# Node products of a graph network: biases added by TensorE, read-out moved to ScalarE and batched on VectorE

## The chip, the cores and the metric

One Trainium2 chip, one core of it. The metric is the device time of one execution in microseconds (us). The kernel is written by hand, with semaphores: each engine runs its own list of instructions in the order in which the code issues them, and waits on counters that others raise. The engines are TensorE (PE, matrix products into PSUM), VectorE (DVE), ScalarE (ACT), GpSimd (POOL, here the issuer of indirect DMAs) and SyncE (SP, the issuer of plain DMAs).

## The reference, cut to what matters

Four graph layers run one after the other over 12500 nodes with 64 features and 212500 edges; each is followed by a residual and a layer norm. The change is about the node work of layer three (a GIN layer with a batch norm) and layer four (a transformer layer).

```
# layer three, node part: h = (x + sum over in-edges of x[src]) @ W + b
#   batch norm over nodes, relu;  x = layernorm(x + h)
# layer four, node part before the edges (in the same stage of the kernel):
q       = (x @ Wq + bq).reshape(N, 4, 16)
q       = q * (1.0 / sqrt(16))
msg_src = x @ W_src + b_src
msg_dst = x @ W_dst                      # no bias
...
# layer four, node part after the edges:
out = attn.reshape(N, 64) @ W_proj + b_proj
x   = layernorm(x + out)
```

## The kernel before

The kernel is a chain of phases with a barrier between them: for each layer an edge phase (about 2000 us and more), a short carry phase, and a node phase. Two node phases are touched: `batchnorm_phase` (called stage three here) and `result_phase` (stage four). In the trace their tiles are named `nodes_...`, as are those of the node phases of layers one and two.

The 12544 padded nodes lie as 128 partitions x 98 blocks of 64 features. Two blocks make a pair, 49 pairs in all. A phase goes over the pairs in eight parts: `FALLING` is 8, 8, 8, 8, 7, 5, 3, 2 pairs, `RISING` is 2, 3, 5, 7, 8, 8, 8, 8.

`NodeProduct` multiplies the nodes by a weight. For each part PE transposes the pairs (line 1052), ACT copies the transposes to SBUF (`xt`, line 1072), and PE multiplies one pair at a time (line 1063) into one of four PSUM banks, pair k into bank k % 4; from the fifth pair on it waits until the bank's last reader is done (`s_done`). The reader is DVE, which calls `finish` for each pair. With `w3` the product is 384 columns wide for a pair, with `w` it is 128.

Stage three has two halves. In the first, POOL gathers the 98 blocks of edge sums (`gather_nodes`, line 967), and each part becomes y = (x + sum) @ W + b: DVE adds b at line 1565, a pair at a time. Then come the statistics of the batch norm. In the second half (`RISING`) DVE, for part p, applies batch norm, relu and residual (lines 1656 to 1658) and the layer norm (`Norm`: lines 1006 to 1016 on DVE, squares and roots on ACT at 1026 and 1029). After that it takes part p - 1: for each pair it adds the biases `b3` while it reads PSUM (lines 1569 and 1570), then it scales q (line 1665), multiplies by `bk` and sums over heads (1666, 1667), which raises `s_tab`. On `s_tab` SP stores three tables and POOL scatters the part, one indirect DMA for a block (`scatter_nodes`, line 977), 98 in all. The transformer's edge phase starts behind the barrier at the end.

Stage four gathers 98 blocks on POOL (line 967, `FALLING`). DVE, for part p, divides by the softmax sums (lines 2045 to 2053), which gives PE its y, and then takes part p - 1: it reads the products, adds `b` pair by pair into `tmp` (line 2004), adds `tmp` to x (line 2058) and normalizes. SP stores the result. ACT's order in a part is the copy of the transposes, then the norm.

In both phases DVE calls the helper `step`, which makes it wait for the instruction just issued before it issues the next.

## Time and profile before

| | |
|---|---|
| median of 3 runs | 9139.42 us (9138.31 to 9139.63) |
| the profiled execution, its own time | 9146.56 us |
| span of the profiled execution | 9144.8 us |
| busy: POOL, DVE, PE, ACT | 74%, 54%, 34%, 9% of the span |
| stage three, its first gather to its last scatter | 6558 to 6856 us |
| stage four, its first gather to its last DVE instruction | 8981 to 9142 us |

A page of the profile gives busy shares over the whole span. The two stages that the change touches are 298 and 161 us long, so nothing of them can be read off a share of 9145 us; they are read from the timeline, instruction by instruction. A row of the timeline that begins with a start time holds one or several equal instructions of one engine; the time in brackets is how long the engine sat idle before it, and after the arrow what it waited for.

### The profile page before, as it was taken

To read this page: it belongs to the slowest core of one execution; us is meant where nothing else is said; L and a number is where in the kernel's file an instruction comes from. 1 tells how busy PE (TensorE), PEld (TensorE's weight loads), DVE (VectorE), ACT (ScalarE), POOL (GpSimd) and SP (SyncE) were. 2 spreads that over 40 slices of the span, in tenths; PEclk is the share of its full clock that TensorE was granted. 3 is DMA by queue.
4 is the path that set the end of the run, shared out by engine and by line. 5 is a ranking of instruction groups with operands and counts; after the bars stand their busy time and mean duration, and the time that the engine had idled before them with its cause. 6 is when DMAs were issued, how large, how long until landed. Compare 5 with 4: busy or idle time off the path is not lost. (4 is left out here: it accounts for less than half of the span.)

```text
span 9144.8 us, 109090 instructions
## 1 busy us (share of the span) xinstructions
PE 3137.9 (34%) x14959; PEld 2023.2 (22%) x14959; DVE 4900.7 (54%) x13990; ACT 862.1 (9%) x1699; POOL 6736.4 (74%) x7064
## 2 busy tenths in 40 slices
PE   5532221001000000000055455445045666666662
PEld 4422111001000000000021111111024445554541
DVE  9999665223224242423612121122258999999985
ACT  5300000000000000000122222112010000000001
POOL 7777777777777777777577777777767777777774
PEclk9999999996555555555566766666566777777675
DMA  1234444451233332232234333433234433434431
GB/s 49 69 129 127 112 112 112 121 196 60 50 71 71 71 71 70 72 71 65 98 92 127 112 111 110 119 106 106 78 92 154 143 128 129 154 125 142 143 125 56
DMA packets 414920, 949.33 MB, mean 104 GB/s; under 512 B 190883, under 2 KB 213074, under 8 KB 386847
## 3 DMA queue, kind: packets, MB, share of 16 engines
q0 software_dynamic: 225760, 239.45, 11.9%
q1 hardware_dynamic: 96675, 359.11, 11.9%
q10 hardware_dynamic: 91806, 344.51, 11.1%
q14 instruction: 594, 4.87, 0.2%
q8 instruction: 85, 1.39, 0.1%
HBM read 503.73 MB, written 438.76 MB: 103 GB/s over the span
## 5 line engine op out<-in xcount | busy, mean ns | idle before, releaser
L726 POOL DMA_INDIRECT edges_rows<-table,edges_idx x1632 | 1541.3, 944 | 507.5 <-issue 497.4
L341 POOL DMA_INDIRECT edges_rows<-x,edges_src x1608 | 1517.3, 944 | 518.5 <-issue 490.4
L1267 POOL DMA_INDIRECT edges_rows<-table,edges_src x1602 | 1515.9, 946 | 489.4 <-issue 488.8
L341 POOL DMA_INDIRECT first_rows<-table,first_src x1301 | 1250.2, 961 | 396.9 <-issue 396.6
L354 DVE TENSOR_TENSOR_SCAN edges_rows<-edges_keep,edges_last,edges_rows 128x64 f32<-128x64 f32 x1536 | 373.9, 324 | 1462.4 <-DMA edges_rows<-x,edges_src 1462.4
L820 DVE TENSOR_TENSOR_SCAN edges_at<-edges_factors,edges_at 128x64 f32<-128x64 f32 x3432 | 844.4, 325 | 0.0
L1362 PE MATMUL edges_score<-edges_w_edge,edges_attr 128*128 128x32 f32 x416 | 93.9, 402 | 1927.5 <-DMA edges_attr<-in_e 1927.5
L162 PE MATMUL first_count<-first_oh_lo,first_oh_hi 128*98 128x128 bf16 x3328 | 404.3, 315 | 787.1 <-DVE first_oh_lo L136 787.1
L1970 PE MATMUL edges_turned<-g_ident,edges_rows 128*128 128x128 f32 x1664 | 508.9, 397 | 398.6 <-DMA edges_rows<-table,edges_idx 311.7
L354 DVE TENSOR_TENSOR_SCAN first_rows<-first_flags,first_last,first_rows 128x64 f32<-128x64 f32 x1536 | 373.8, 325 | 500.9 <-issue 183.0
L1525 PE MATMUL edges_pre<-edges_hid,edges_fc 128*128 128x512 f32 x416 | 363.7, 971 | 776.5 <-ACT edges_hid L1479 776.1
L1299 DVE TENSOR_TENSOR edges_delta<-edges_rows,edges_at 128x256 f32<-128x256 f32 x26 | 11.1, 428 | 1088.9 <-issue 1011.3
L162 PEld LDWEIGHTS first_count<-first_oh_lo,first_oh_hi 128*98 128x98 bf16 x3328 | 360.5, 202 | 830.9 <-DVE first_oh_lo L136 830.9
L1985 PE MATMUL edges_keys<-edges_w_kv,edges_weight 128*128 128x128 f32 x1664 | 413.3, 337 | 338.2 <-DVE edges_weight L1868 332.2
L1362 PEld LDWEIGHTS edges_score<-edges_w_edge,edges_attr 128*128 128x128 f32 x416 | 90.6, 331 | 1931.1 <-DMA edges_attr<-in_e 1808.7
L1973 PE MATMUL edges_turned<-g_ident,edges_at 128*64 128x128 f32 x3328 | 460.3, 365 | 0.0
L1970 PEld LDWEIGHTS edges_turned<-g_ident,edges_rows 128*128 128x128 f32 x1664 | 325.6, 245 | 574.5 <-DMA edges_rows<-table,edges_idx 327.9
L820 DVE TENSOR_TENSOR_SCAN edges_run<-edges_factors,edges_run 128x64 f32<-128x64 f32 x1728 | 428.3, 325 | 0.0
L820 DVE TENSOR_TENSOR_SCAN edges_run<-edges_falls,edges_run,edges_rows 128x64 f32<-128x64 f32 x1664 | 411.6, 327 | 0.9
L136 DVE TENSOR_TENSOR first_oh_lo<-first_iota,first_flags 128x1408 bf16<-128x1408 bf16 (+1 forms) x208 | 404.5, 1945 | 0.0
L1985 PEld LDWEIGHTS edges_keys<-edges_w_kv,edges_weight 128*128 128x128 f32 x1664 | 316.2, 237 | 383.9 <-DVE edges_weight L1868 344.2
L1531 PE MATMUL edges_pre<-edges_hid,edges_fc 128*128 128x512 f32 x416 | 362.2, 971 | 90.6 <-ACT edges_hid L1485 90.6
(309 smaller groups left out, 6105.3 us busy)
## 6 DMA issues: line engine op xcount, KB each, us to landing
run_softmax<-edges_run SPq DMA_DIRECT2D x52, 2304.0 KB
at_dst<-first_zeros ACTq DMA_DIRECT2D x26, 4224.0 KB
edges_at<-at_dst ACTq DMA_DIRECT2D x26, 4224.0 KB
edges_rows<-table SPq DMA_DIRECT2D x4096, 0.3 KB
edges_rows<-table SPq DMA_DIRECT2D x4096, 0.2 KB
edges_rows<-x SPq DMA_DIRECT2D x3968, 0.2 KB
edges_rows<-table ACTq DMA_DIRECT2D x3840, 0.3 KB
edges_attr<-in_e ACTq DMA_DIRECT2D x26, 2048.0 KB
```

Source lines behind the costliest of these rows:

```text
L136: nc.vector.tensor_tensor(hist["oh_lo"][:, s, 0:own, :], hist["iota"][:, :].unsqueeze(1).to_broadcast([P, own, P]), bc(lo, P), ALU.is_equa ...
L162: last = nc.tensor.matmul(hist["count"][0:HI, c0:c0 + P], hist["oh_hi"][:, s, u, :], hist["oh_lo"][:, s, u, :], start=False, stop=False, s ...
L341: pool.indirect_dma_start(out=rows[:, k, u, :], out_offset=None, in_=table, in_offset=bass.IndirectOffsetOnAxis(ap=src[:, ch * STEP + u:ch ...
L354: last = nc.vector.tensor_tensor_scan(out=line, data0=keep, data1=line, initial=last_row[:, (ch - 1) % 2, f:f + 1] if ch else 0.0, op0=ALU ...
L726: pool.indirect_dma_start(out=rows[:, slot, u, 0:width], out_offset=None, in_=table, in_offset=bass.IndirectOffsetOnAxis(ap=idx[:, slot, u ...
L820: return nc.vector.tensor_tensor_scan(out=flat[:, ds(f + rw, STEP, rw)], data0=keep, data1=dflat[:, ds(df, STEP, dw)], initial=flat[:, ds( ...
L1267: pool.indirect_dma_start(out=rows[:, k, u, :], out_offset=None, in_=dram["table1"], in_offset=bass.IndirectOffsetOnAxis(ap=src[:, ch * ST ...
L1525: nc.tensor.matmul(pre[1][:, r % 2, :], w[1][:, :], hid[0][:, r % 2, :], start=True, stop=True).then_inc(s_mm[1], 1)
L1531: nc.tensor.matmul(pre[2][:, r % 2, :], w[2][:, :], hid[1][:, r % 2, :], start=True, stop=True).then_inc(s_mm[2], 1)
L1970: nc.tensor.matmul(out, rows[:, h, j:j + 2, :].rearrange("p a f -> p (a f)"), g["ident"][:, :], start=True, stop=False, skip_group_check=True)
L1973: last = nc.tensor.matmul(out[a * FEAT:(a + 1) * FEAT, :], at[:, h, 1 + j + a, FEAT:2 * FEAT], g["ident"][:, :], start=False, stop=a == 1, ...
L1985: last = nc.tensor.matmul(bank[:, i % 2, k * P:(k + 1) * P], weight[:, h, 4 * i + k, :], w_kv[:, part * P:(part + 1) * P], start=True, sto ...
```

## The change

`NodeProduct` gets a `bias`. If it is given, PE follows each pair's product with a second matmul into the same columns of PSUM, which accumulates: a stationary operand of one row of ones and the bias row, repeated for both blocks. It also gets units: where four pairs fit in a bank (a product of 128 columns), up to four pairs share one bank and are read by one call of `finish`; the 384 columns of `w3` and the 144 of layer one stay at one pair. The reader's loop is now `read`, on any engine, and the wait for all of a part is `ready`.

- Stage three, second half: PE adds `b3`; ACT reads the products from PSUM with two copies a pair; DVE only waits for them. The scaling of q by 0.25 is gone from the parts: DVE scales the q columns of `w3` and `b3` once, at the start of the stage, and PE waits for that before the second half.
- Stage three, first half: DVE still adds b, but for up to four pairs at once.
- Stage four: PE adds `b`; DVE adds the products of up to four pairs at once from PSUM to x, without `tmp`.

```diff
@@ -1034,14 +1034,23 @@
-    def __init__(self, nc, m, g, name, x, w, width, finish, banks=None, parts=FALLING):
-        self.nc, self.g, self.x, self.w, self.width, self.finish = nc, g, x, w, width, finish
+    def __init__(self, nc, m, g, name, x, w, width, finish, banks=None, parts=FALLING, bias=None):
+        self.nc, self.g, self.x, self.w, self.width, self.finish, self.bias = nc, g, x, w, width, finish, bias
         self.turned, self.out, self.xt = banks or (m.ps("turned", [P, 2, 512]), m.ps("out", [P, 4, 512]),
...
                        for k, count in ((0, (len(pairs) + 1) // 2), ((len(pairs) + 1) // 2, len(pairs) // 2))]
+
+        self.units = [(k + i, min(self.per_bank, count - i)) for k, count in self.groups for i in range(0, count, self.per_bank)]
+
+    @property
+    def per_bank(self):
+        return 4 if 8 * self.width <= 512 else 1
+
+    def units_of(self, pairs):
+        return [(u, first, count) for u, (first, count) in enumerate(self.units) if pairs.start <= first < pairs.stop]
     def pe(self, pe, part):
@@ -1056,12 +1065,18 @@
             k0, count = self.groups[n]
-            for k in range(count):
-                pair = k0 + k
-                if pair >= 4:
-                    pe.wait_ge(self.s_done, pair - 3)
-                self.nc.tensor.matmul(self.out[:, pair % 4, 0:2 * self.width], self.xt[:, n % 2, k, :],
-                                      self.w[:, :], start=True, stop=True).then_inc(self.s_mm, 1)
+            for u, first, held in self.units_of(range(k0, k0 + count)):
+                if u >= 4:
+                    pe.wait_ge(self.s_done, u - 3)
+                for k in range(held):
+                    out = self.out[:, u % 4, 2 * self.width * k:2 * self.width * (k + 1)]
+                    last = self.nc.tensor.matmul(out, self.xt[:, n % 2, first - k0 + k, :], self.w[:, :],
+                                                 start=True, stop=self.bias is None)
+                    if self.bias is not None:
+                        last = self.nc.tensor.matmul(out, self.g["ones"][0:1, :],
+                                                     self.bias[0:1, :].unsqueeze(1).to_broadcast([1, 2, self.width]),
+                                                     start=False, stop=True)
+                    last.then_inc(self.s_mm, 1)
     def act(self, act, part):
@@ -1073,12 +1088,17 @@
                                       ACT.Copy).then_inc(self.s_xt, 1)
-    def dve(self, dve, part):
-        for pair in self.pairs[part]:
-            dve.wait_ge(self.s_mm, pair + 1)
-            self.finish(pair, self.out[:, pair % 4, 0:2 * self.width].rearrange("p (b f) -> p b f", b=2)
+    def read(self, engine, part):
+
+
+        for u, first, count in self.units_of(self.pairs[part]):
+            engine.wait_ge(self.s_mm, first + count)
+            self.finish(slice(2 * first, 2 * (first + count)),
+                        self.out[:, u % 4, 0:2 * self.width * count].rearrange("p (b f) -> p b f", f=self.width)
                         ).then_inc(self.s_done, 1)
-        dve.wait_ge(self.s_done, self.pairs[part].stop)
+
+    def ready(self, engine, part):
+        engine.wait_ge(self.s_done, self.units_of(self.pairs[part])[-1][0] + 1)
 def node_view(ap):
@@ -1559,17 +1580,17 @@
             m.sem(n) for n in ("sum", "first", "y", "total", "shift", "mean", "square", "bstd", "tab", "spread"))
+        s_scaled = m.sem("scaled")
         norm = Norm(nc, m, g, "n", x, y, stat, RISING)
...
         prod = NodeProduct(nc, m, g, "y", acc, w, FEAT,
-                           lambda k, ps: nc.vector.tensor_tensor(y[:, 2 * k:2 * k + 2, :], ps, over_blocks(b, 2), ALU.add))
-
-        def finish(k, ps):
-            bias = b3[:, :].unsqueeze(1).to_broadcast([P, 2, 3 * FEAT])
-            nc.vector.tensor_tensor(tab[:, 2 * k:2 * k + 2, 0:2 * FEAT], ps[:, :, 0:2 * FEAT], bias[:, :, 0:2 * FEAT], ALU.add)
-            return nc.vector.tensor_tensor(tab[:, 2 * k:2 * k + 2, QROW:QALL], ps[:, :, 2 * FEAT:], bias[:, :, 2 * FEAT:], ALU.add)
-
-        prod3 = NodeProduct(nc, m, g, "q", x, w3, 3 * FEAT, finish, (prod.turned, prod.out, prod.xt), RISING)
+                           lambda bl, ps: nc.vector.tensor_tensor(y[:, bl, :], ps, over_blocks(b, size_of(bl)), ALU.add))
+
+        def finish(bl, ps):
+            nc.scalar.activation(tab[:, bl, 0:2 * FEAT], ps[:, :, 0:2 * FEAT], ACT.Copy)
+            return nc.scalar.activation(tab[:, bl, QROW:QALL], ps[:, :, 2 * FEAT:], ACT.Copy)
+
+        prod3 = NodeProduct(nc, m, g, "q", x, w3, 3 * FEAT, finish, (prod.turned, prod.out, prod.xt), RISING, b3)
         starts = sorted({b for bl in FALLING for half in halves(bl) for b in (half.start, REAL)})
@@ -1613,6 +1634,8 @@
             dve.wait_ge(s_in, 128)
+            for both in (w3[:, :].rearrange("p (a f) -> p a f", a=2)[:, :, 0:FEAT], b3[:, 0:FEAT]):
+                nc.vector.tensor_scalar(both, both, float(HDIM) ** -0.5, None, ALU.mult).then_inc(s_scaled, 1)
             for part in range(PARTS + 1):
@@ -1620,7 +1643,8 @@
                 if part >= 1:
-                    prod.dve(dve, part - 1)
+                    prod.read(dve, part - 1)
+                    prod.ready(dve, part - 1)
                 if part == 1:
@@ -1658,11 +1682,10 @@
                 if part >= 1:
-                    prod3.dve(dve, part - 1)
+                    prod3.ready(dve, part - 1)
                     bl = blocks_of(part - 1, RISING)
                     q, tmp = tab[:, bl, 0:FEAT], acc[:, bl, :]
-                    step(nc.vector.tensor_scalar(q, q, float(HDIM) ** -0.5, None, ALU.mult))
                     step(nc.vector.tensor_tensor(tmp, q, over_blocks(bk, size_of(bl)), ALU.mult))
@@ -1678,9 +1701,13 @@
             nc.scalar.activation(std[:, :], std[:, :], ACT.Sqrt, bias=g["eps"][:, :]).then_inc(s_bstd, 1)
-            for part in range(PARTS):
-                norm.act(act, part)
-                prod3.act(act, part)
+            for part in range(PARTS + 1):
+                if part < PARTS:
+                    norm.act(act, part)
+                if part >= 1:
+                    prod3.read(act, part - 1)
+                if part < PARTS:
+                    prod3.act(act, part)
         @block.tensor
@@ -1702,6 +1729,7 @@
             squares.then_inc(s_tot, 1)
+            pe.wait_ge(s_scaled, 2)
             for part in range(PARTS):
@@ -2001,7 +2029,7 @@
         prod = NodeProduct(nc, m, g, "", y, w, FEAT,
-                           lambda k, ps: nc.vector.tensor_tensor(tmp[:, 2 * k:2 * k + 2, :], ps, over_blocks(b, 2), ALU.add))
+                           lambda bl, ps: nc.vector.tensor_tensor(x[:, bl, :], x[:, bl, :], ps, ALU.add), bias=b)
         block = stack.enter_context(nc.Block(no_gpsimd_drain=True))
@@ -2052,10 +2080,8 @@
                 if part >= 1:
-                    prod.dve(dve, part - 1)
-                    bl = blocks_of(part - 1)
-                    xp = x[:, bl, :]
-                    step(nc.vector.tensor_tensor(xp, xp, tmp[:, bl, :], ALU.add))
+                    prod.read(dve, part - 1)
+                    prod.ready(dve, part - 1)
                     norm.dve(dve, step, part - 1, s_x)
@@ -2066,6 +2092,7 @@
         def _(pe):
+            pe.wait_ge(s_in, 64)
             for part in range(PARTS):
```

On ACT, in the second half of stage three, around parts 1 to 3 (3, 5 and 7 pairs). `nodes_xt` is the copy of the transposes, `nodes_tab` the table that is stored and scattered. Before:

```order
L1072 ACTIVATE nodes_xt<-nodes_turned 128x256
L1072 ACTIVATE nodes_xt<-nodes_turned 128x128
L1026 ACTIVATE nodes_y<-nodes_x 128x320 x2
L1029 ACTIVATE nodes_stat<-nodes_stat,g_eps 128x5 x2
L1072 ACTIVATE nodes_xt<-nodes_turned 128x384
L1072 ACTIVATE nodes_xt<-nodes_turned 128x256
```

The same place in the changed kernel:

```order
L1087 ACTIVATE nodes_xt<-nodes_turned 128x256
L1087 ACTIVATE nodes_xt<-nodes_turned 128x128
L1026 ACTIVATE nodes_y<-nodes_x 128x320 x2
L1029 ACTIVATE nodes_stat<-nodes_stat,g_eps 128x5 x2
L1590 ACTIVATE nodes_tab<-nodes_out 128x2x128
L1591 ACTIVATE nodes_tab<-nodes_out 128x2x64
L1590 ACTIVATE nodes_tab<-nodes_out 128x2x128
L1591 ACTIVATE nodes_tab<-nodes_out 128x2x64
L1590 ACTIVATE nodes_tab<-nodes_out 128x2x128
L1591 ACTIVATE nodes_tab<-nodes_out 128x2x64
L1087 ACTIVATE nodes_xt<-nodes_turned 128x384
L1087 ACTIVATE nodes_xt<-nodes_turned 128x256
```

The reads of a part stand behind the norm of the next one and ahead of the copies of its transposes.

On DVE, in stage four, part 3 (8 pairs) behind the preparation of part 4. Before:

```order
L2053 TENSOR_TENSOR nodes_y<-nodes_y,nodes_tmp 128x896
L2004 TENSOR_TENSOR nodes_tmp<-nodes_out,nodes_b 128x128 x8
L2058 TENSOR_TENSOR nodes_x<-nodes_x,nodes_tmp 128x1024
L1006 TENSOR_REDUCE nodes_stat<-nodes_x 128x8
L1007 TENSOR_SCALAR nodes_stat<-nodes_stat 128x8
```

The same place in the changed kernel:

```order
L2081 TENSOR_TENSOR nodes_y<-nodes_y,nodes_tmp 128x896
L2032 TENSOR_TENSOR nodes_x<-nodes_x,nodes_out 128x512 x2
L1006 TENSOR_REDUCE nodes_stat<-nodes_x 128x8
L1007 TENSOR_SCALAR nodes_stat<-nodes_stat 128x8
```

Eight additions of 128 columns and one of 1024 have become two of 512.

## Rows read from the trace of the kernel before

**Rows 1.** The page's first line: the span.

```profile
span 9144.8 us, 109090 instructions
```

**Rows 2.** Timeline of POOL, scatters of stage three: start us, us, engine, what [idle <-releaser].

```profile
6753.49 1.69 POOL L977 DMA_INDIRECT at_dst<-nodes_tab,g_firstrow  x1 [4.75 <-DVE nodes_tab L1667]
...
6773.58 0.96 POOL L977 DMA_INDIRECT at_dst<-nodes_tab,g_firstrow  x1 [0.32 <-issue]
...
6855.23 0.96 POOL L977 DMA_INDIRECT at_dst<-nodes_tab,g_firstrow  x1 [0.30 <-issue]
```

**Rows 3.** Waits of SP's queue, 6690 to 6872: waited for, us in total, times, longest.

```profile
SPq L1547 <- PEq L1547: 23.7, 1, 23.7
```

**Rows 4.** Timeline of DVE, second half of stage three: part 6, then part 5's read-out.

```profile
6772.34 1.22 DVE L1656 TENSOR_TENSOR nodes_y<-nodes_y,nodes_std 128x1024 f32<-128x1024 f32 x1
...
6782.39 0.41 DVE L1569 TENSOR_TENSOR nodes_tab<-nodes_out,nodes_b 128x256 f32<-128x256 f32 x1
...
6782.92 0.41 DVE L1569 TENSOR_TENSOR nodes_tab<-nodes_out,nodes_b 128x256 f32<-128x256 f32 x1
...
6789.08 0.69 DVE L1665 TENSOR_SCALAR nodes_tab<-nodes_tab 128x1024 f32<-128x1024 f32 x1
...
6792.20 1.22 DVE L1656 TENSOR_TENSOR nodes_y<-nodes_y,nodes_std 128x1024 f32<-128x1024 f32 x1
```

**Rows 5.** Timeline of PE: last four pairs of part 5, first four of part 6.

```profile
6783.15 5.23 PE L1063 MATMUL nodes_out<-nodes_w,nodes_xt 128*128 128x384 f32 x8 [10.66 <-DVE nodes_tab L1570]
...
6789.51 2.85 PE L1063 MATMUL nodes_out<-nodes_w,nodes_xt 128*128 128x384 f32 x8 [0.25 <-ACT nodes_xt L1072]
```

**Rows 6.** Windows: us, busy PE PEld DVE ACT POOL (x), granted PE clock, DMA share, GB/s.

```profile
9106.00:9120.00 14.00, 5.24 (x23) 4.58 (x23) 12.68 (x31) 2.36 (x6) 9.22 (x9) 0.50 0.23 62
6773.00:6793.00 20.00, 8.96 (x24) 5.00 (x24) 17.48 (x35) 2.91 (x6) 15.42 (x16) 0.74 0.64 157
```

**Rows 7.** Timeline of ACT: 256 columns, two of 128 back to back, a root.

```profile
6691.88 0.42 ACT L1678 ACTIVATE nodes_acc<-nodes_y 128x256 f32<-128x256 f32 x1 [0.61 <-DVEq L1635]
...
6702.48 0.49 ACT L1072 ACTIVATE nodes_xt<-nodes_turned 128x128 f32<-128x128 f32 x2 [1.16 <-PE nodes_turned L1052]
...
6780.71 0.30 ACT L1029 ACTIVATE nodes_stat<-nodes_stat,g_eps 128x8 f32<-128x8 f32 x1 [0.49 <-DVE nodes_stat L1011]
```

**Rows 8.** Timeline of stage four: gathers on POOL, and the DVE instruction that needs them.

```profile
9088.07 0.95 POOL L967 DMA_INDIRECT nodes_acc<-run_softmax,g_lastrow  x1 [0.30 <-issue]
...
9090.65 0.19 DVE L2045 TENSOR_SCALAR nodes_inv<-nodes_acc 128x56 f32<-128x56 f32 x1 [4.26 <-DMA nodes_acc<-run_softmax,g_lastrow]
...
9102.66 1.24 POOL L967 DMA_INDIRECT nodes_acc<-run_softmax,g_lastrow  x1 [0.30 <-issue]
...
9106.18 0.22 DVE L2045 TENSOR_SCALAR nodes_inv<-nodes_acc 128x40 f32<-128x40 f32 x1
```

**Rows 9.** Timeline of DVE in stage four: each read-out's first row, and the norm's behind it.

```profile
9095.84 0.87 DVE L2004 TENSOR_TENSOR nodes_tmp<-nodes_out,nodes_b 128x128 f32<-128x128 f32 x4
...
9099.93 0.69 DVE L1006 TENSOR_REDUCE nodes_stat<-nodes_x 128x8 f32<-128x512 f32 x1
...
9110.34 0.87 DVE L2004 TENSOR_TENSOR nodes_tmp<-nodes_out,nodes_b 128x128 f32<-128x128 f32 x4
...
9113.88 0.62 DVE L1006 TENSOR_REDUCE nodes_stat<-nodes_x 128x7 f32<-128x448 f32 x1
...
9122.71 0.87 DVE L2004 TENSOR_TENSOR nodes_tmp<-nodes_out,nodes_b 128x128 f32<-128x128 f32 x4
...
9125.06 0.49 DVE L1006 TENSOR_REDUCE nodes_stat<-nodes_x 128x5 f32<-128x320 f32 x1
```

**Rows 10.** Timeline of PE in stage four, parts 5 and 7.

```profile
9118.86 2.08 PE L1063 MATMUL nodes_out<-nodes_w,nodes_xt 128*128 128x128 f32 x8 [5.40 <-ACT nodes_xt L1072]
...
9136.65 1.23 PE L1063 MATMUL nodes_out<-nodes_w,nodes_xt 128*128 128x128 f32 x4 [3.61 <-ACT nodes_xt L1072]
```

**Rows 11.** Timeline of DVE in the next phase: 512 columns with one operand in PSUM.

```profile
6919.97 0.69 DVE L1868 TENSOR_TENSOR edges_weight<-edges_turned,edges_weight 128x512 f32<-128x512 f32 x1
```

More of the change, by code:

```diff
@@ L1112, in first_nodes_phase @@
         prod = NodeProduct(nc, m, g, "", x, w, ATT,
-                           lambda k, ps: nc.vector.tensor_copy(tab[:, 2 * k:2 * k + 2, :], ps))
+                           lambda bl, ps: nc.vector.tensor_copy(tab[:, bl, :], ps))
         block = stack.enter_context(nc.Block(no_gpsimd_drain=True))
@@ L2054, in _ @@
                 if part >= 1:
-                    prod.dve(dve, part - 1)
-                    bl = blocks_of(part - 1)
-                    xp = x[:, bl, :]
-                    step(nc.vector.tensor_tensor(xp, xp, tmp[:, bl, :], ALU.add))
+                    prod.read(dve, part - 1)
+                    prod.ready(dve, part - 1)
                     norm.dve(dve, step, part - 1, s_x)
```

## The prediction

> **What bounds the kernel now.** I read the page first: the span is 9144.8 us [rows 1], and the work touched is two node phases of 298 and 161 us. So the question is not which engine is busiest over the whole, but which wait ends last in each of them, and for that I read the timelines of POOL, DVE, PE and ACT there.
>
> In the second half of stage three POOL ends last. From 6753.49 (part 3, where it had waited for DVE's table) to its last scatter at 6855.23 it never waits again [rows 2]: 78 scatters in 102.7 us, 1.32 each. SP waits 23.7 us at the barrier for the others, so its stores don't set the end [rows 3]. The end is therefore the moment at which part 3 is ready, plus 78 scatters, as long as later parts stay ahead of POOL. They are not far ahead: part 4's scatters start at 6773.58 [rows 2], and its table was ready when DVE went on at 6772.34 [rows 4], 1.2 us earlier. DVE is the bound up to part 3, and nearly one behind it.
>
> In stage four POOL's gathers bound the parts up to part 4: DVE idles 4.26 us until 9090.65 [rows 8]. From there to the end DVE is busy with the last parts, and a microsecond off its list is one off the end, with one catch: part 5's last gather starts at 9102.66 [rows 8]. Part 4's needed 9090.65 - 9088.07 = 2.58 us from start to use, so part 5 can't be used before about 9105.4 (2.58, and 0.2 for the longer gather). DVE takes it at 9106.18 now. Of what part 3's read-out saves, only 0.8 us counts.
>
> **The change, part by part.** Stage three, second half. The row at 6782.39 and the one at 6782.92 show that DVE reads a pair in 0.53 us [rows 4]. Eight pairs would be 4.2, and took 6.69 (to 6789.08); the other 2.4 are mostly waits for PE, which from the fifth pair on needs a free bank: four pairs took it 5.23 us there, 1.31 a pair, and 2.85 at 6789.51, 0.71 a pair [rows 5]. The granted clock was 0.74 over this stretch [rows 6], so these are its two levels, 1.2 and 2.4 GHz, nearly unmixed. Behind the reads stands the scaling, 0.69 + 0.04. The change takes reads and scaling from DVE, and puts a wait for ACT there.
>
> ACT reads a pair in two copies. It took 0.42 us for 256 columns and 0.49 for two copies of 128 back to back [rows 7], so a pair is 0.55 to 0.67 us, DVE's price or a little more. The Trainium skill ("ScalarE: Activation LUTs", rules for kernel authors) sends simple arithmetic to VectorE; by its cost line (186 ns + 0.833 ns a column, neighbours overlapping by 93 ns) my estimate for a pair is 0.51 us, so here the move would cost nothing in itself, and the rows agree nearly.
>
> The bias product is in no row. Its stationary operand has one row, but 128 columns like all others, and it streams the same 384 columns in the same type. The nearest row is the product itself: I take the same price, 2.6 us a pair at the low clock and 1.4 at the high one for both. From below it is bounded by nothing, from above by half as much again, if its weight load isn't hidden. The Trainium skill ("TensorE: Matmul & The Clock Gate", what each phase is for) says that a load takes its time from the columns, not the rows; by that the full price holds.
>
> Now the parts. Parts 0 to 2 have 10 pairs: DVE loses 10 x 0.53 = 5.3 us and 1.0 of scaling. Instead it waits for ACT, 10 x 0.55 to 0.67, less the lead that ACT has. In part 6 its last root ends at 6781.01 [rows 7], 1.4 us before DVE is done with the norm (6782.39); in the small parts 0.5 to 1.0, together 2.2. So 3.3 to 4.5 are waited, and 1.8 to 3.0 gained; I take 2.5. All but one of these pairs fit in the four banks ahead of the reader, so PE's doubled work is mostly under cover of DVE's preparation and norm, 10.05 us in a large part (6772.34 to 6782.39).
>
> In a part of 8 pairs that cover is used up. ACT frees the first bank at 6781.0 + 0.6; PE then needs four pairs, 5.7 us at the high clock or 10.5 at the low one; ACT's last read 0.6. DVE goes on at 6787.9 or 6792.7, where it now goes on at 6789.81: 1.9 earlier or 2.9 later, even at 7.6 us for the four pairs. For part 3, with three pairs behind the bank limit, 2.0 earlier to 1.6 later. PE works 8.96 of 20 us there now [rows 6]; it will be busy most of the time, and in the rows the second burst, close behind other work, is the fast one. So I take mostly the high clock: 0.8 gained in part 3, and parts 4 to 6 even, within their lead. Some scatters that coincide with DVE's scaling are longer than the usual 0.96 us, which could give another 1. Stage three: 2.5 + 0.8 + 0.2 = **3.5 us gained**. The two scalings of w3 and b3 run while DVE waits for the first gathers; they cost nothing there, and would cost 0.5 if they did not. The first half has gathers as its bound, and its last parts are one or two pairs to a unit: 0, within 0.3.
>
> Stage four. Part 3's read-out with the addition to x takes 9099.93 - 9095.84 = 4.09 us; two additions of 512 columns with an operand in PSUM are 2 x 0.69, less 0.09 of overlap [rows 11], 1.3. That is 2.8 saved, of which 0.8 counts. Part 4: 9113.88 - 9110.34 = 3.54 becomes 1.2, 2.3 saved. Part 5: 9125.06 - 9122.71 = 2.35 becomes 1.0, 1.4 saved [rows 9]. Part 6 in proportion 0.6. On PE a pair takes 0.52 us (2.08 for four) [rows 10] at the low clock, 0.50 [rows 6], and will take 1.04: part 5's five pairs then end at 9118.86 + 5.2 = 9124.1, after DVE wants the second unit at 9123.2 (9122.71 and an addition of 384 columns, about 0.5), a loss of 0.9; part 7's two pairs stand uncovered at 9136.65, 1.0 more on PE, 0.5 of it regained by the dropped addition. Sum 0.8 + 2.3 + 1.4 + 0.6 = 5.1, less 0 (high clock) to 1.5 (low): **4.3 gained**, bounds 3.6 and 5.1.
>
> Together 7.8 us. The sum is made against the profiled span, 9144.8 (its execution took 9146.56), which lies 5.4 above the median of the runs, 9139.42; I take the difference off the median: **9131.6 us**.
>
> **The rivals.** *PE becomes the bound.* If the clock stays at 1.2 GHz, a part of 8 pairs keeps PE for 8 x (2.6 + 0.24 of transposes) + 0.6 = 23.4 us, against 19.86 for DVE's round (6792.20 - 6772.34). Four such parts after part 3 at 6752.6 end at 6846, and 16 scatters of 1.26 follow: 6866, 10 later than now. With stage four's 3.6 gained the kernel is slower by 6: 9146. It decides from 7.6 us for four pairs on. For it speaks that PE is at 1.2 GHz after each long pause now; against it, that the pauses vanish. The Trainium skill (same page, the clock gate) has it that the low clock is the resting state and that activity releases it, which would weaken this rival. Chance 0.12.
>
> *A dear bias product.* If the one-row operand or the repeated bias row made it three times as long as the product, four pairs of 384 would take 11 us and more at the high clock, and each part of 8 pairs about 12 more on PE (23 to 24 us at the high clock, over 40 at the low one): 20 to 80 us slower, about 9175. Nothing in the rows speaks for it. Chance 0.03.
>
> *All covered.* The high clock throughout and ACT at 0.55: 5 us at part 3, 1.5 on POOL, 5.1 in stage four: 9128. Chance 0.17.
>
> *The time goes back to the waits.* ACT's reads or PE eat what DVE saves in stage three (0), and stage four gives 3.6: 9136. Chance 0.18.
>
> **How the numbers follow.** My case, 9129 to 9134, has 0.45; 0.05 is left for what none of these names. With the two beside it 0.8 lies between 9126 and 9138; the runs shown differ by 1.3 us, and code that moved may shift long phases by a few more, so I give 9124 to 9143, which takes in the milder half of the first rival. A measurement of this kernel tells about 0.2%, 18 us, from no change. All cases but the second stay within that: faster by more 0.03, within 0.93, slower by more 0.04.
>
> **What would show it.** Right: in stage three the scatters of part 3 start 3 to 4 us earlier against the stage's start, and run on without a wait; DVE has a wait of some 5 us for ACT in each part of 8 pairs; PE's share there doubles and its clock rises towards 0.9. In stage four part 5 waits for its gather, briefly, and DVE's additions of 512 columns are 0.6 to 0.7 us each; the time from the use of part 4's gather (9090.65 now) to the end falls by about 4. Wrong: POOL waits for a table behind part 3, a bias row longer than its product, or a difference outside these two stages, which I can't foresee, and which would outweigh both.

## The result, and the profile after

The changed kernel takes **9170.58 us** (median of 7 runs, 9161.11 to 9177.85), the kernel before in the same session 9139.63 us (7 runs, 9136.5 to 9142.8): ratio 1.0031, 95% interval 1.0021 to 1.0041. It is 31 us slower. The forecast was 9131.6 us, 9124 to 9143. The profiled execution has a span of 9167.9 us, against 9144.8 [rows 1].

To see where the time went, I cut each trace at three instructions of POOL: the first gather of stage three, the first indirect DMA behind its barrier (`edges_start<-quer`), and the first gather of stage four.

| us | before | after |
|---|---|---|
| stage three | 6558.16 to 6859.13: 300.97 | 6556.54 to 6883.49: 326.95 |
| the edge phase between | 2122.09 | 2118.49 |
| stage four, to the end | 8981.22 to 9144.8: 163.6 | 9001.98 to 9167.9: 165.9 |

Stage three carries 26.0 us of the loss, stage four 2.3. The two spans are 23.1 us apart, because the edge phase was 3.6 shorter and the start of stage three 1.6 earlier in the one profile after. The edge phase has the same code in both; over all profiles of this study it was 2115 to 2124, which is the scatter that a single profile has. The stages are compared by the profiles, the whole kernel by the medians.

POOL's timeline in stage three of the changed kernel (start us, us, engine, line, what, idle before and its releaser) shows the first scatter of each part from part 3 on, and the first indirect DMA behind the barrier:

```profile
6754.69 1.69 POOL L977 DMA_INDIRECT at_dst<-nodes_tab,g_firstrow  x1 [7.76 <-DVE nodes_tab L1690]
...
6779.57 1.68 POOL L977 DMA_INDIRECT at_dst<-nodes_tab,g_firstrow  x1 [6.14 <-DVE nodes_tab L1690]
...
6806.60 1.68 POOL L977 DMA_INDIRECT at_dst<-nodes_tab,g_firstrow  x1 [5.76 <-DVE nodes_tab L1690]
...
6833.62 0.96 POOL L977 DMA_INDIRECT at_dst<-nodes_tab,g_firstrow  x1 [5.75 <-DVE nodes_tab L1690]
...
6860.65 0.96 POOL L977 DMA_INDIRECT at_dst<-nodes_tab,g_firstrow  x1 [7.13 <-DVE nodes_tab L1690]
...
6883.49 0.98 POOL L1827 DMA_INDIRECT edges_start<-quer,g_dst  x1 [2.95 <-PEq L1977]
```

In [rows 2] no scatter behind part 3's first waited. Now POOL waits 5.8 to 7.8 us for each part's table, and from part 4 on the parts follow one another every 27.03 us (6779.57, 6806.60, 6833.62, 6860.65). DVE is the engine named, but it waits itself. From its timeline, the first instruction behind the read-out of parts 4 and 5, and from ACT's timeline, copies of part 4: the first pair's two, then the first copy of the second, the fifth and the sixth pair:

```profile
6776.82 1.23 DVE L1689 TENSOR_TENSOR nodes_acc<-nodes_tab,nodes_bk 128x1024 f32<-128x1024 f32 x1 [12.39 <-ACT nodes_tab L1591]
...
6803.84 1.23 DVE L1689 TENSOR_TENSOR nodes_acc<-nodes_tab,nodes_bk 128x1024 f32<-128x1024 f32 x1 [14.54 <-ACT nodes_tab L1591]
```

```profile
6762.87 0.36 ACT L1590 ACTIVATE nodes_tab<-nodes_out 128x256 f32<-128x256 f32 x1
6763.13 0.27 ACT L1591 ACTIVATE nodes_tab<-nodes_out 128x128 f32<-128x128 f32 x1
6763.29 0.38 ACT L1590 ACTIVATE nodes_tab<-nodes_out 128x256 f32<-128x256 f32 x1
...
6766.77 0.38 ACT L1590 ACTIVATE nodes_tab<-nodes_out 128x256 f32<-128x256 f32 x1 [2.06 <-PE nodes_out L1076]
...
6769.93 0.38 ACT L1590 ACTIVATE nodes_tab<-nodes_out 128x256 f32<-128x256 f32 x1 [2.60 <-PE nodes_out L1076]
```

DVE waits 12 to 15 us for ACT. ACT reads the four pairs that are ready one behind the other, waits 2.06 us for the fifth, and then 2.60 us before each further pair, always for a bias product (L1076). The chain ends at PE. Its timeline, a node product and a bias product in turn:

```profile
6777.93 1.65 PE L1073 MATMUL nodes_out<-nodes_w,nodes_xt 128*128 128x384 f32 x2
6779.50 1.65 PE L1076 MATMUL nodes_out<-nodes_b,g_ones 1*128 1x384 f32 x2
6781.08 1.65 PE L1073 MATMUL nodes_out<-nodes_w,nodes_xt 128*128 128x384 f32 x2
```

and a window of the same stretch (us, busy PE, PEld, DVE, ACT, POOL with counts, granted PE clock, DMA share, GB/s):

```profile
6780.00:6800.00 20.00, 20.00 (x27) 6.00 (x25) 8.86 (x15) 4.80 (x16) 15.43 (x16) 0.50 0.61 155
```

PE works 20.00 of 20 us, and its clock stays at 0.50, 1.2 GHz. Before, it worked 8.96 of 20 at a mean clock of 0.74 [rows 6]. A product starts on average 1.577 us after the one before it, with one row or with 128, so a pair takes 3.15 us; the product alone took 1.31 [rows 5]. Eight pairs are 25.2 us and their transposes 1.8, together the 27.0 us of a part.

The low clock is not there all the time. In two windows earlier in the stage it is 1.00, and the same two kinds of product stand in turn, 0.84 us apart there:

```profile
6751.51 1.97 PE L1061 MATMUL nodes_turned<-g_ident,nodes_x 128*128 128x128 f32 x8
...
6754.75 0.91 PE L1076 MATMUL nodes_out<-nodes_b,g_ones 1*128 1x384 f32 x2
...
6759.79 0.91 PE L1076 MATMUL nodes_out<-nodes_b,g_ones 1*128 1x384 f32 x2
```

```profile
6736.00:6740.00 4.00, 3.94 (x10) 1.18 (x8) 3.83 (x8) 0.82 (x2) 3.09 (x4) 1.00 0.99 237
6756.00:6760.00 4.00, 4.00 (x11) 1.39 (x10) 3.86 (x6) 0.26 (x1) 3.09 (x4) 1.00 1.00 267
```

In stage four the same is seen at a smaller scale. PE's timeline, and DVE's read-outs of part 4:

```profile
9122.87 0.80 PE L1073 MATMUL nodes_out<-nodes_w,nodes_xt 128*128 128x128 f32 x2 [4.88 <-ACT nodes_xt L1087]
9123.60 0.79 PE L1076 MATMUL nodes_out<-nodes_b,g_ones 1*128 1x128 f32 x2
9124.32 0.80 PE L1073 MATMUL nodes_out<-nodes_w,nodes_xt 128*128 128x128 f32 x2
```

```profile
9110.90 0.19 DVE L2073 TENSOR_SCALAR nodes_inv<-nodes_acc 128x56 f32<-128x56 f32 x1 [6.70 <-DMA nodes_acc<-run_softmax,g_lastrow]
...
9129.63 0.68 DVE L2032 TENSOR_TENSOR nodes_x<-nodes_x,nodes_out 128x512 f32<-128x512 f32 x1
9133.11 0.55 DVE L2032 TENSOR_TENSOR nodes_x<-nodes_x,nodes_out 128x384 f32<-128x384 f32 x1 [2.80 <-PE nodes_out L1076]
```

A pair takes PE 1.45 us (9124.32 - 9122.87), where 0.52 stood [rows 10]. DVE's additions are as short as foreseen, but it waits 2.80 us for PE between two of them. From the use of part 4's gather to the end it is 57.0 us (9110.90 to 9167.9), where it was 54.15 [rows 8].

### The profile page after: what moved, and what is told of

Its sections match the earlier page's. It is cut to its first block and busy times, and to the rows that moved or that the text cites. A ratio compares the mean times of both kernels' runs of the same rounds, so it can differ in the third digit from the quotient of the medians.

```text
span 9167.9 us, 109398 instructions
## 1 busy us (share of the span) xinstructions
PE 3282.2 (36%) x15155; PEld 2077.4 (23%) x15155; DVE 4854.6 (53%) x13812; ACT 887.9 (10%) x1797; POOL 6730.6 (73%) x7064
```

## The experiments

Theory A: the loss is PE's. The one-row bias products take more than their share (0.3 us on each product), and with them PE stays at the low clock for most of the stage, so that PE, not POOL, sets the pace. Rival B: the loss is in the doubled number of products as such. Rival C: it is in the move of the read-out to ACT, or in stage four's units of four pairs, which hold banks longer. Each row of this table is a median with its interval against the kernel before on the same chip (9141.1 to 9143.0 us there), and the two stages from the profile; the last column is the granted clock from 6780 to 6800.

| kernel | us | ratio, 95% interval | stage three | stage four | clock |
|---|---|---|---|---|---|
| before (first session) | 9139.63 | | 301.0 | 163.6 | 0.67 |
| changed (first session) | 9170.58 | 1.0021 to 1.0041 | 327.0 | 165.9 | 0.50 |
| e1 bias product 128 rows | 9131.40 | 0.9974 to 0.9993 | 294.2 | 157.5 | 0.83 |
| e2 no bias product | 9128.61 | 0.9972 to 0.9991 | 290.3 | 156.6 | 0.83 |
| e3 stage four alone | 9144.19 | 0.9989 to 1.0009 | 302.2 | 165.4 | 0.67 |
| e4 stage three alone | 9175.86 | 1.0020 to 1.0045 | 335.3 | 164.4 | 0.50 |
| e5 bias product 32 rows | 9177.43 | 1.0024 to 1.0050 | 323.5 | 165.4 | 0.50 |
| e6 bias product 64 rows | 9168.25 | 1.0016 to 1.0035 | 335.6 | 165.4 | 0.50 |
| e7 128 rows, 127 of them zero | 9130.99 | 0.9976 to 0.9995 | 296.6 | 157.6 | 0.84 |
| e8 b added to x by DVE at once | 9136.86 | 0.9984 to 1.0002 | 295.9 | 163.8 | 0.83 |
| e9 one-row products in groups | 9144.21 | 0.9991 to 1.0009 | 301.7 | 165.4 | 0.67 |
| e10 DVE adds stage three's biases | 9145.87 | 0.9992 to 1.0011 | 304.3 | 157.8 | 0.67 |
| e11 e1 once more | 9129.67 | 0.9975 to 0.9993 | 294.2 | 157.7 | 0.83 |
| e12 e8 in seven additions | 9129.88 | 0.9979 to 0.9997 | 294.4 | 158.5 | 0.83 |

**e1: 128 rows in place of one.** As many products, of the same columns, into the same banks.

```diff
-  matmul(out, ones[0:1, :], bias[0:1, :] twice, start=False, stop=True)
+  matmul(out, ones[:, :],   bias[:, :] twice,   start=False, stop=True)   # bias tiles times 1/128
```

> The changed kernel, with bias products over all 128 rows instead of one (ones of 128 rows against a bias tile divided by 128; the same columns, the same count of products). Theory A: the one-row products don't release the PE clock, so PE works without a pause at 1.2 GHz in stage three; then here the granted clock there rises from 0.5 towards 1.0, a pair falls from 3.15 us to about 1.5, and the stage (first gather to the first indirect DMA behind the barrier, 327 us changed, 301 before) comes back to 297 to 303; kernel 9140 to 9148. Rival B: the clock stays low whatever the rows, and twice the products is the whole cause: 327 and about 9170, as the changed kernel.

It is 11.6 us faster than the kernel before (9143.03 us in its session). PE's timeline of this kernel, the first products of one half part:

```profile
6754.88 1.62 PE L1073 MATMUL nodes_out<-nodes_w,nodes_xt 128*128 128x384 f32 x2 [5.41 <-ACT nodes_tab L1591]
6756.29 1.49 PE L1076 MATMUL nodes_out<-nodes_b,g_ones 128*128 128x384 f32 x2
6757.57 1.09 PE L1073 MATMUL nodes_out<-nodes_w,nodes_xt 128*128 128x384 f32 x2
...
6759.78 0.81 PE L1076 MATMUL nodes_out<-nodes_b,g_ones 128*128 128x384 f32 x2
6760.43 0.81 PE L1073 MATMUL nodes_out<-nodes_w,nodes_xt 128*128 128x384 f32 x2
```

and its window:

```profile
6780.00:6800.00 20.00, 14.05 (x41) 8.06 (x40) 12.04 (x17) 6.77 (x22) 15.42 (x16) 0.83 0.62 157
```

After a pause the products start 1.28 us apart and soon 0.645 (on average from 6759.14 on). PE is busy 14 of 20 us, and POOL, with 15.42 us busy, has its unbroken chain back: part 3's scatters start 188.1 us into the stage (before 195.3), and none behind waits. Rival B falls: the number of products is doubled here too, and the loss is gone. Rival C falls too, since ACT reads out here as well, and stage four's units are the same.

**e2: no bias products** (the biases of both stages are left out of the result).

```diff
-  prod3 = NodeProduct(..., RISING, b3)      prod = NodeProduct(..., bias=b)
+  prod3 = NodeProduct(..., RISING)          prod = NodeProduct(...)
```

> The changed kernel without any bias product in stages three and four; the biases b3 and b are left out of the result. What is left is ACT's read-out, the scaled w3 and the additions of four pairs. Both theories A and B: faster than before, stage three 294 to 297 us and stage four (first gather to the end of the span, 165.9 changed, 163.6 before) about 158.5; kernel 9127 to 9132. Rival C, that ACT's read-out is the slow part: stage three over 301.

It is 3 us below e1, with overlapping intervals; in the profiles its stages are 3.9 and 0.9 us shorter. So full-row bias products cost some 3 to 5 us. Without them the rest of the change gains 14 us (9143.03 to 9128.61). The forecast's 7.8 us had the bias products in it, and is to be held against e1's 11.6.

**e3 and e4: one stage alone.** In e3 stage three is as before, in e4 stage four.

```diff
 e3: -  activation(tab, ps, Copy) twice; bias=b3      +  DVE: tensor_tensor(tab, ps, bias) twice, scaling behind
 e4: -  x += ps, four pairs; bias=b                   +  tmp = ps + b, pair by pair; x += tmp
```

> Only stage four changed, stage three as before. From the trace of the changed kernel its stage four is 2.3 us longer than before; so kernel 9139 to 9145, and stage four 165 to 166.5. Rival: the 31 us lie outside stage three (code that moved), then more than 9150.

> Only stage three changed, stage four as before. Stage three 326 to 328 us, 24 more than before less some 3 of a shorter wait behind the barrier: 9158 to 9168. With the run that changes only stage four the two should add up to the change's 23 to 31.

Stage four alone (e3) can't be told from the kernel before; stage three alone (e4) makes the whole loss, 33 us. That is above the 9158 to 9168 us expected for e4, and the two losses together, 34 us, lie above the 23 to 31 expected. e4's stage three takes 335.3 us, 8 more than in the changed kernel with the same code: there the clock was 0.65 and 0.66 in the windows from 6720 to 6760, here it is 0.50 from 6720 to 6860 throughout. The runs of kernels with few-row products in turn spread widely (e6: 9152.57 to 9177.07), which may have the same reason; only one run of each has a trace.

**e5, e6: 32 and 64 rows; e7: 128 rows with zeros.** They ask whether the rows or the values matter, and how many rows.

```diff
 e5: ones[0:32, :], bias[0:32, :] times 1/32        e6: the same with 64
 e7: ones[:, :], bias[:, :] with rows 1 to 127 zero
```

> The changed kernel with bias products over 32 rows of ones and of bias tiles divided by 32, in place of one row (stages three and four). The number of products, their columns and the bank they write are the same. If the clock of TensorE goes by how many rows the products drive, and one row in every second product was too little, 32 rows may be too little as well: granted clock 0.50 to 0.60 in the second half of stage three, 9145 to 9175 us. If any product of more than one row is enough, it rises as with all 128 rows (0.83 to 0.93) and the time is that kernel's, 9127 to 9135. The pitch of a product at the low clock says whether the 0.3 us that a product cost beyond 1.28 us (1.577 with one row, 1.28 with 128) shrinks with the rows: by a graded cost 1.5, by a cost of any switch between row counts 1.58, by a cost of one row alone 1.28. I expect the clock to stay low in most of the stage (6 in 10) and 1.58.

> The same with 64 rows and bias tiles divided by 64. If the clock goes by driven rows, a mean of 96 rows a product stands where 64.5 stood with one row, 80 with 32 rows and 128 in the full one: I expect it to rise (0.75 or more from 6740 us on in six cases of ten) and 9127 to 9145 us; if it stays at 0.50, 9150 to 9175. The pitch of a product at the low clock is 1.58 if any switch of row counts costs 0.3 us, and about 1.4 if the cost goes with the rows that are left out.

> The same with all 128 rows of ones, but bias tiles whose rows 1 to 127 are zero (multiplied by the first column of the identity), not divided. The array's rows are all driven as in the kernel with full rows, and only what one row carries isn't zero, as in the changed kernel. If rows driven is what counts, this is the full-row kernel again: clock 0.83 to 0.93 in the second half of stage three, pitch 1.28 and 0.645 us, 9127 to 9135 us. If the chip measures work by the values (zeros as idle), it is the changed kernel in clock (0.50) but with a pitch of 1.28, so about 2.6 us a pair, 21 to 23 us a part of eight pairs, 9135 to 9150. I give the first 8 in 10.

The windows from 6780 to 6800 of e6 and then of e7:

```profile
6780.00:6800.00 20.00, 20.00 (x32) 7.17 (x31) 12.01 (x17) 6.00 (x18) 9.77 (x9) 0.50 0.55 134
```

```profile
6780.00:6800.00 20.00, 14.03 (x41) 7.97 (x40) 12.06 (x17) 6.77 (x22) 15.41 (x16) 0.84 0.63 157
```

64 rows behave as one does. e6's expectation fell: I had given 6 in 10 to a rise of the clock. Of its two prices the 1.58 us of "any switch of row counts" is the one seen. e5's expectation held in price and, in the main, in clock, and its median of 9177.43 us lies 2 above its range. PE's timeline of e6 shows the 1.577 us unchanged:

```profile
6790.88 1.65 PE L1076 MATMUL nodes_out<-nodes_b,g_ones 64*128 64x384 f32 x2
6792.45 1.65 PE L1073 MATMUL nodes_out<-nodes_w,nodes_xt 128*128 128x384 f32 x2
```

The extra 0.3 us doesn't shrink with the rows left out; e7 has neither the extra nor the low clock. So it is the number of rows that the instruction names, not the values in them.

e5 also shows what few-row products do not do. Late in its stage three the clock rose behind eight transposes, and stayed up with products over 32 and 128 rows in turn:

```profile
6834.81 1.97 PE L1061 MATMUL nodes_turned<-g_ident,nodes_x 128*128 128x128 f32 x8
...
6837.93 0.91 PE L1076 MATMUL nodes_out<-nodes_b,g_ones 32*128 32x384 f32 x2
```

```profile
6830.00:6835.00 5.00, 5.00 (x8) 1.69 (x8) 0.00 (x0) 0.64 (x3) 1.91 (x2) 0.50 0.12 41
6840.00:6845.00 5.00, 5.00 (x13) 1.77 (x12) 0.00 (x0) 1.66 (x6) 3.78 (x5) 1.00 1.09 251
```

So few-row products in turn with full ones don't take a high clock away; they mostly fail to bring it up. In the second half of stage three the clock rose five times in the midst of such products, twice in the changed kernel (at 6733.95 and 6754.75) and three times in e5; each time seven or eight transposes, which are products over 128 rows, stood just ahead. They are no guarantee: behind the eight at 6776.13 of the changed kernel it stayed low, and in e4 and e6 it never rose. What decides is open.

**e9: one-row products in groups.** Stage three's four node products first, then their four bias products.

```diff
-  for each pair: node product, bias product
+  for each pair of the group: node product
+  for each pair of the group: bias product (one row)
```

> The changed kernel with stage three's one-row bias products put together: the node products of a group (up to four pairs, each in its own bank) come first, then their bias products, so a group of four changes between 128 rows and one row twice and not eight times. Stage four as in the changed kernel. If the 0.3 us that a product costs beyond 1.28 us (1.577 at the low clock) belongs to each change of row count, most of it goes: 16 products of a part take 16 x 1.28 + 4 x 0.3 = 21.7 us in place of 25.2, a part of eight pairs takes 23.5 us in place of 27.0, and the stage 326.95 - 4 x 3.5 = 313 us: 9157 us if the clock stays at 0.50. If the extra belongs to a one-row product itself and to the one behind it, a quarter or less goes. If runs of node products alone bring the clock up, it is 9130 to 9145. I expect 9157 (9145 to 9172).

```profile
6761.63 5.46 PE L1073 MATMUL nodes_out<-nodes_w,nodes_xt 128*128 128x384 f32 x8 [3.05 <-ACT nodes_tab L1597]
6767.02 3.09 PE L1083 MATMUL nodes_out<-nodes_b,g_ones 1*128 1x384 f32 x8
```

```profile
6767.00:6771.00 4.00, 4.00 (x17) 2.47 (x16) 0.27 (x1) 2.48 (x9) 3.09 (x4) 0.93 0.20 68
6780.00:6800.00 20.00, 17.18 (x40) 8.56 (x40) 11.42 (x18) 6.98 (x22) 15.68 (x15) 0.67 0.59 151
```

Above are PE's timeline of this kernel and two windows. Four node products take 5.39 us (6767.02 - 6761.63), 1.35 each, where 1.28 each would be 5.12: one extra of some 0.3 for the group and not one for each, so the extra belongs to the change between row counts. The four one-row products behind take 0.76 us each, so PE runs faster there; the clock is 0.93 from 6767 to 6771, and 0.67 on average from 6780 to 6800. The stage is 301.7 us, 25 less than with the same one-row products in turn, and 11 less than the 313 that I had expected, because the clock rose too. The kernel's 9144.21 us lie just under the 9145 to 9172 that I gave. The order alone takes back the whole loss, though not the gain.

This leaves two readings of the low clock that no run separates: too few rows in every second product, or the extra at each change, in which PE may stand although the profile counts it as busy (an estimate: by 1.28 of 1.577 us it works 81% of the time). For the second speak e6, where 64 rows did no better than one, and e9, where as many one-row products as in the changed kernel did not keep the clock down.

**e10: DVE adds stage three's biases** to a finished part of the table; stage four as in e1.

```diff
+  tensor_tensor(tab[:, bl, 0:2*FEAT], same, bias, add)      # 128x2048
+  tensor_tensor(tab[:, bl, QROW:QALL], same, bias, add)     # 128x1024
```

> Stage three without bias products: ACT reads out as in the changed kernel, and DVE adds the biases to a finished part of the table with two instructions (2 x 64 columns and 64 columns a block, 16 blocks), SBUF operands only. Stage four has the bias product over 128 rows (bias tile divided by 128). In the kernel without bias products stage three took 290.3 us. By the row of the run before, in which DVE added 6272 elements a row in 6.69 us out of SBUF while one of POOL's indirect issues stood 6.76 us, every such addition holds POOL up for its own length. Then the 12 additions, 98 blocks x 192 = 18,816 elements a row, about 20 us together, of which the four parts' share under POOL's unbroken scatters (some 10 to 12 us) lengthens the stage: 301 to 304 us, 9139 to 9144 us. If POOL isn't held by it, only the two additions ahead of part 3's scatters count, 3.3 us: 294 us, 9131. I expect the first.

```profile
6787.44 2.29 DVE L1690 TENSOR_TENSOR nodes_tab<-nodes_tab,nodes_b 128x2048 f32<-128x2048 f32 x1 [4.77 <-ACT nodes_tab L1591]
6788.21 2.36 POOL L977 DMA_INDIRECT at_dst<-nodes_tab,g_firstrow  x1 [0.30 <-issue]
```

**e8: b added to all of x by DVE** while stage four waits for its first gather; stage three as in e1. **e12: the same in seven additions.**

```diff
 e8:  +  x = x + b                                 # 128x6272, one instruction
 e12: +  for b0 in range(0, BLKS, 14): x[:, b0:b0+14, :] += b      # seven of 128x896
```

> Stage three with full-row bias products (ACT reads out, as in the first experiment), and in stage four no bias product: DVE adds the bias to all of x once before the first gather is in, and reads four pairs at once as in the changed kernel. Stage three as in the full-row kernel, 294 us against 301 of before. In stage four the bias products' 35 pairs leave PE (0.85 us a pair at the low clock, 0.43 at the high one) and DVE has one addition of some 8 to 9 us in the time in which it waits for the first gather; where that is covered, stage four is that of the kernel without bias products (156.6 us) against 157.5 with them. Expected 9130 us (9124 to 9136), ratio 0.998 to 0.999 against before. If the addition to x is not covered (x's load is late), it is up to 9 us worse: 9139.

> The kernel in which DVE adds the bias to x ahead of stage four (stage three with full-row bias products), but in seven additions of 14 blocks (896 elements a row, about 1.1 us each) in place of one of 6272 elements. In the one-instruction kernel an indirect issue of POOL's beside the 6.69 us addition took 6.76 us in place of 0.94, and the stage 163.8 us in place of the 157 of its siblings. If POOL is only held until the end of the one DVE instruction beside which it asks, seven short ones cost each issue at most a fraction of a us, since POOL issues every 1.25 us anyway: first gather to its data ready about 21 to 23 us, stage four 157 to 159, 9128 to 9132 us. If it is the amount of DVE work out of SBUF that holds POOL, splitting gives nothing: 27 us, 163.8, 9136 us. I expect the first, 9130.

DVE and POOL in e8's timeline:

```profile
8982.74 0.94 POOL L967 DMA_INDIRECT nodes_acc<-run_softmax,g_lastrow  x1 [0.30 <-issue]
8983.24 6.69 DVE L2069 TENSOR_TENSOR nodes_x<-nodes_x,nodes_b 128x6272 f32<-128x6272 f32 x1 [16.12 <-DMA nodes_bv<-in_bv]
8983.99 6.76 POOL L967 DMA_INDIRECT nodes_acc<-run_softmax,g_lastrow  x1 [0.31 <-issue]
```

and in e12's:

```profile
8979.80 7.89 DVE L2071 TENSOR_TENSOR nodes_x<-nodes_x,nodes_b 128x896 f32<-128x896 f32 x7 [15.62 <-DMA nodes_bv<-in_bv]
...
8981.07 1.81 POOL L967 DMA_INDIRECT nodes_acc<-run_softmax,g_lastrow  x1 [0.30 <-issue]
8983.19 0.94 POOL L967 DMA_INDIRECT nodes_acc<-run_softmax,g_lastrow  x1 [0.30 <-issue]
8984.44 1.83 POOL L967 DMA_INDIRECT nodes_acc<-run_softmax,g_lastrow  x1 [0.31 <-issue]
```

One long addition on an idle DVE holds a gather of POOL's for 6.76 us in place of 0.94, and stage four is 6.3 us longer than e1's (163.8 against 157.5). The same additions in seven pieces cost POOL 0.87 and 0.89 us, and the stage is 158.5. In e10 the additions of 2048 columns do it too: 2.36 us for a scatter beside one of 2.29. Its stage three takes 304.3 us, at the upper end of what I expected, and its 9145.87 us lie 2 above it. Against e2, whose stage three has no biases at all, it is 14.1 us: 7.3 until part 3's first scatter, the longer way to the table, and 6.8 over the 78 scatters behind it, where the holds are. That spends the gain of ACT's read-out.

**e11: e1 once more, with more runs.**

> The kernel with bias products over all 128 rows once more, in more rounds, to narrow its interval against the kernel before: 9131 us (9128 to 9134), ratio 0.998 to 0.999.

9129.67 us, interval 0.9975 to 0.9993. The versions with a gain and all biases (e1, e7, e11, e12) lie at 9130 to 9131 us, 11 to 13 us below the kernel before and some 40 below the changed one. They can't be told from one another. e8's interval reaches to 1.0002, so its gain is not shown.

## Why the prediction was wrong

**The clock, which decided.** The forecast said 9131.6 us, faster; the kernel is slower, at 9170.58. The step that failed is "So I take mostly the high clock: 0.8 gained in part 3, and parts 4 to 6 even". Its ground was that PE "will be busy most of the time" and that the second burst, close behind other work, was the fast one. PE was busier than foreseen, 20.00 of 20 us, and stayed at 1.2 GHz where it counted (0.50 in every window of 20 us from 6780 to 6880). In the rows of before every product drove 128 rows; I carried their clock over to an engine whose every second product drives one. e1 and e7 show the high clock (0.83 to 0.84) with only the rows of the bias products changed. These two and e9 show that few-row products in turn with full ones were the cause, and not the amount of work; why they keep the clock low stays open.

The sentence on the clock gate in the Trainium skill ("TensorE: Matmul & The Clock Gate"), that activity releases the low clock, was read as busy time. The windows with PE busy 20.00 of 20 us at 0.50 disagree with that reading.

**The price of a bias product.** "I take the same price, 2.6 us a pair at the low clock and 1.4 at the high one for both" is mis-sized. Measured are 3.15 us a pair at the low clock and 1.68 at the high one (0.84 a product from 6754.75 to 6759.79). The upper bound, "half as much again, if its weight load isn't hidden", allowed for the bias product's 1.577 against 1.31, but the extra fell on the node product as well, which no term had. For a product of 128 columns it is the same 0.30 us (0.724 against e1's 0.427, both at the low clock), so it is weighty there: 1.45 us a pair, where the forecast had 1.04.

The Trainium skill (same page, what each phase is for, and the part on loading the stationary operand) has a load of 32 rows take as long as one of 128. The runs agree that the rows left out don't matter (1, 32 and 64 alike) but show an extra that it doesn't have, in each kernel in which two row counts follow one another.

**The rivals.** The first one, "PE becomes the bound", is what happened: POOL waits for a table in every part behind part 3. It had 0.12 and 9146 us, from 23.4 us a part (its terms add up to 23.3). A part took 27.03, 3.6 more: the 16 extras of 0.3 us are 4.7 us, and against them go the 0.6 for the last read, which doesn't hold PE up, and 0.5 on the price of the products and transposes at 1.2 GHz. With 27.03 its own sum gives four parts at 3.6 more, 14.5 us, on top of 9146, and stage four a loss of 2 where it had 3.6 gained: 9166, near what was measured. The second rival, "a dear bias product", had 0.03 and 9175 us, nearer to the measured time, but by luck: it wanted a product three times as long, and the bias product takes as long as the node product beside it. It is the low clock and the extra together that cost this much. With the low clock alone a part would be 22.4 us (16 x 1.28 + 1.9), some 10 us lost over four parts; with the extra alone, at the high clock, it would be about 14.5 (16 x 0.84 + 1), under POOL's 20 for 16 scatters. These two figures are worked out from the rows; no run separates them.

**ACT's copies** were too dear in the forecast: "0.55 to 0.67 us" a pair. In sequence a pair takes 0.42 us (6762.87 to 6763.29), each copy starting before the last one's end.

**Stage three's gain**, where the clock is high, was larger than "3.5 us gained". In e1 it is 6.8. Part 3's scatters start 7.2 us earlier, and 6.5 of that are there by part 2's first scatter. The first half, which had "0, within 0.3", gave 1.6 of them: from its last gather's issue to the sums of the statistics it takes 6.54 us in e1, 9.37 before (in every kernel that reads up to four pairs at once there it is 6.5 to 6.6). That is 2.8 less; 1.2 are lost again because e1's last gather came that much later in the stage. Parts 0 to 2 gave the other 4.95, for which I had taken 2.5. DVE's waits for ACT in them are short (e1's timeline):

```profile
6705.71 0.43 DVE L1690 TENSOR_TENSOR nodes_acc<-nodes_tab,nodes_bk 128x256 f32<-128x256 f32 x1 [0.28 <-ACT nodes_tab L1591]
6714.44 0.56 DVE L1690 TENSOR_TENSOR nodes_acc<-nodes_tab,nodes_bk 128x384 f32<-128x384 f32 x1 [0.31 <-ACT nodes_tab L1591]
6726.29 0.83 DVE L1690 TENSOR_TENSOR nodes_acc<-nodes_tab,nodes_bk 128x640 f32<-128x640 f32 x1 [1.33 <-ACT nodes_tab L1591]
```

They are 1.9 us together, where 3.3 to 4.5 were set against the gain. Part 3 itself added 0.7, where I had 0.8.

**Stage four's gain**, "4.3 gained, bounds 3.6 and 5.1", is 6.1 us in e1 and a loss of 2.3 in the changed kernel, 1.8 in e3. The sum starts at the use of part 4's gather; from there e1 gains 5.1 (49.06 us against 54.15), the upper bound, and the other 1.0 lies ahead of it, where no term stood. In the changed kernel the same stretch loses 2.9. The mechanism was right (part 5 waits 1.66 us for its gather in e1, 1.69 in the changed kernel; an addition of 512 columns takes 0.68); the catch was again PE's pair at 1.45.

**What would show it** named one right place: "POOL waits for a table behind part 3". The next sign, "a bias row longer than its product", did not come: both rows are 1.65 us, since the extra falls on both. The clock that "rises towards 0.9" is seen with bias products over all rows (0.83 to 0.93 in e1 from 6720 to 6820), and not in the changed kernel, where no window of 20 us is above 0.66.

## What to carry to other kernels

Folding an addition into TensorE as a product of one row isn't free even when TensorE has time: write it with all 128 rows (zeros below the first do, as in e7, or values divided by 128), or at least put the few-row products behind one another (e9 lost nothing against the kernel before, and gained nothing). Before an engine with a clock of two levels gets more work, price the case at the low level as the main one unless rows show the same kind of instruction at the high one. When the new chain fits only at the high level, that is the risk of the change.

## What the hardware showed beyond that

- Products over 1, 32 and 64 rows in turn with products over 128 rows: granted clock 0.50 for most of the stage with PE busy 20.00 of 20 us, though such a stretch can run at 1.00 once the clock is up (e5, 6840 to 6845). Over 128 rows, with zeros in 127 of them: 0.84 at 14.03 of 20.
- A change of row count between two products: 0.30 us on each, for 384 columns (1.577 against e1's 1.28) and for 128 (0.724 against 0.427) at the low clock, and 0.2 at the high one (0.84 against 0.645).
- An addition on DVE with both operands in SBUF holds back an indirect DMA whose issue POOL begins meanwhile until its end: 6.76 us beside one of 6.69, 2.36 beside one of 2.29. The issue ends 0.8 us behind DVE's instruction both times (8990.75 against 8989.93; 6790.57 against 6789.73). The Trainium skill ("SBUF — State Buffer", SBUF: two separate sides) calls the port pair that DVE and GpSimd share an exclusive lock, held for the whole instruction. The rows agree, and e12 shows that cutting the instruction up gives POOL its turn between the pieces.
